# Five sequences instead of four in a hand-ordered two-layer kernel

## The chip, the cores and the metric

The kernel runs on one core of a Trainium2 chip. A core has five engines with their own in-order instruction queues: TensorE (PE), VectorE (DVE), ScalarE (ACT), GpSimd (POOL) and SyncE (SP, which issues DMAs here). They meet only through semaphores. The metric is the device time of one execution in microseconds.

## The reference

32 sequences of 256 tokens of width 128 go through two layers:

```python
x = x + L0_attn(layernorm(x))   # 8 heads: q, k, v normalised and entangled over 3 depths,
                                # 4 circuits: |pattern|^2 -> softmax over the 8 heads -> sqrt
                                # -> weighted sum of v over heads, clipped, then W_out
x = x + L0_ffn(layernorm(x))    # silu(x Wg) * (x Wu), Wd; hidden width 384
x = x + L1_attn(layernorm(x))   # 16 heads of 8, causal softmax over 256 tokens, then Wo
x = x + L1_ffn(layernorm(x))    # 8 experts, each takes its 64 best tokens of a sequence
```

Everything is fp32. The attention of the first layer mixes the heads of one token; that of the second mixes tokens.

## The kernel before, in words

The weights are prepared first. Then a main loop takes the 32 sequences ("batches" below, one sequence each) through everything but the last line, with a batch's 256 tokens as two tiles of 128. After the loop the kernel chooses tokens (top 64 per expert) and runs the experts.

In the main loop the work of one batch is cut into four stages, each written as one Python generator per engine (`vector_a`, `scalar_a`, `tensor_a`, `gpsimd_a` and so on). A `yield` ends a piece.

- **A** (batch b): layernorm of x, q/k/v of the first layer (`tensor_a`), norms of the heads by a power on POOL (L646), and the three entangling steps on VectorE (L502 to L526) with help of ACT (squares, L697) and POOL (L654, L659).
- **C** (batch b - 1): head patterns on VectorE (L550 to L561) and POOL (L666), softmax and square root (ACT L707, L711), then eight products (L626; k = 0 to 7, of which 3 and 7 are on POOL, the rest on VectorE), which PE sums over heads by eight matmuls each against the identity (L744, "sums" below), clip (L634, L635), output projection (L752), x1 (L609).
- **B** (batch b - 2): layernorm of x1 (`vector_norm` on VectorE, `norm_scale` on POOL L455 to L460, `norm_apply` on ACT L464), gates and up projection (L955, L956), down projection (L962), x2, second layernorm, q/k/v of the second layer (L968, L970), copies of k, q and v on ACT (L881 to L886). Then the scores: for each of eight pairs of heads a masked score matmul group (L985, L988, L991; `scores`), minima on VectorE (L795, L796), two exponents on ACT per head (L898, L899; `exponents`), a transpose of three blocks on PE (L1000; `turn`), its copy on ACT (L906; `turned`), and after every four heads the values (L1010, L1012; `values`). ACT copies the result to o_raw (L921).
- **D** (batch b - 3): transposes of o_raw (L1036), division by the sums, output projection, x3, layernorm, router logits and softmax.

PSUM has eight banks: pa (two) serves A and C; pb, pc and pd (four) serve B and D. In pd lie gates and up projection (three banks), the scores (two pairs of heads, all four banks) and D's work (the fourth bank). pb takes q and k and later the transposes of `turn`; pc takes the transposes of B's norms, the down projection, v and later the values.

The order in which an engine runs the pieces of a round is a string per engine. `B2A1B1D1...` means two pieces of B, one of A, one of B, one of D. `together` runs a string for the stages that exist in a round; `sequences` has three rounds to fill, the loop over 29 rounds, and three to drain. Between engines the pieces wait for one another by semaphores that count; waits that the order of pieces on an engine already implies are not written.

Of the kernel before, what the change touches and what calls it, by code (L numbers as in the profile page):

```python
# [15 lines left out]
E = 128  # L16
# [6 lines left out]
H1N, DK = 16, 8  # L23
NPAIR = H1N // 2
# [18 lines left out]
DVE_B_STEPS = 12  # L43
# [2 lines left out]

POOL_ORDER = "B1C1A1C1D1B1A1C1A1C1A2D1A1C1A1"
ACT_ORDER = "B2A1B1D1A1C1A1C1D1B1D1B1C1B7A1B1D1B7C1B3A1B1A1B3C1B16"  # L50
PE_ORDER = "D1B4D1A1D1A1B1D1B1D1B3C2B1C1B2C1B1C1B6C2B1C1B7C1B2C1B6"
DVE_ORDER = "C1B1C1B1C2A1C2A1C1D1C1D1C2B1C1B1D1C1D1C1D1C1B1C1B2C5A1C1D1A1D1C1B2C1A1C1A2C1B1C1A1B1A2B1D1A1C2A1D1A2B1A1C1B1A2C1B1C1"


def build(nc, A, out):
# [8 lines left out]
    with ctx:  # L64
# [8 lines left out]
        def S(name):  # L73
            if name not in sems:
                sems[name] = ctx.enter_context(nc.semaphore(name))
            return sems[name]
# [695 lines left out]
        def vector_b(v, b):  # L772
            count_b[0] = 0
            L = lambda ins: link_b(v, b, ins)
            v.wait_ge(S("x1_ready"), b + 1)
            yield from vector_norm(v, b, 0, x1)
            yield
            v.wait_ge(S("b_tanh"), b + 1)
            yield from L(v.scalar_tensor_tensor(tanh_g[:, :, :], tanh_g[:, :, :], 1.0, pd[:, 0:NCH, 0:256], ALU.add, ALU.mult))
            v.tensor_tensor(hid_t[:, :, :], tanh_g[:, :, :], pd[:, 0:NCH, 256:512], ALU.mult).then_inc(S("b_hid"), 1)  # L780
            yield
            v.wait_ge(S("b_ffn"), b + 1)

            if not (isinstance(b, int) and b == 0):
                v.wait_ge(S("x3_ready"), b)
            yield from L(v.tensor_tensor(x2[:, :, :], x1[:, :, :], pc[:, 256:512].rearrange("p (t n) -> p t n", t=T), ALU.add))
            yield from vector_norm(v, b, 1, x2)
            yield

            for n in range(NPAIR):  # L790
                s = slice(2 * (n % 2), 2 * (n % 2) + 2)
                if n:
                    yield
                v.wait_ge(S("b_s"), NPAIR * b + n + 1)
                v.tensor_reduce(n_max[:, 0, 2 * n:2 * n + 2], pd[:, s, 0:128], AX, ALU.min)  # L795
                v.tensor_reduce(n_max[:, 1, 2 * n:2 * n + 2], pd[:, s, 128:384], AX, ALU.min).then_inc(S("b_m"), 1)  # L796
            assert count_b[0] == DVE_B_STEPS, count_b[0]
            yield

        def vector_d(v, b):  # L800
# [65 lines left out]
        def scalar_b(act, b):  # L866
            act.wait_ge(S("b_rstd"), 2 * b + 1)
            norm_apply(act, x1, rstd_b, shift_b, xn_b, "b_xn")
            yield
            scalar_xnt(act, b, 0)  # L870
            yield
            act.wait_ge(S("b_gu"), b + 1)
            act.activation(tanh_g[:, :, :], pd[:, 0:NCH, 0:256], ACT.Tanh, scale=0.5).then_inc(S("b_tanh"), 1)
            yield
            act.wait_ge(S("b_rstd"), 2 * b + 2)
            norm_apply(act, x2, rstd_b, shift_b, xn_b, "b_xn")
            yield
            scalar_xnt(act, b, 1)
            yield
            act.wait_ge(S("b_qkv"), b + 1)  # L880
            act.activation(k_t[:, :], pb[:, 256:512], ACT.Copy)  # L881
            for r in SEQ[0::4]:
                act.activation(q_m[:, r, :], pb[:, 0:256], ACT.Identity, scale=q_scale[:, r:r + 1]).then_inc(S("b_qk"), 1)  # L883
                yield
            for c in range(2):
                vv = act.activation(v_own[c], pc[:, 256:512].rearrange("p (x y c d) -> p x y c d", y=2, c=2, d=DK)[:, :, :, c, :],  # L886
                                    ACT.Copy)
            vv.then_inc(S("b_v"), 1)

            def exponents(s):  # L890
                n = s // 2
                bank = pd[:, 2 * (n % 2) + s % 2, :]
                if s % 2 == 0:
                    act.wait_ge(S("b_m"), NPAIR * b + n + 1)
                if s >= 3:
                    act.wait_ge(S("b_p_read"), H1N * b + s - 2)
                p = p_raw[:, s % 3, :]
                act.activation(p[:, 0:128], bank[:, 0:128], ACT.Exp, bias=n_max[:, 0, s:s + 1], scale=-1.0)  # L898
                act.activation(p[:, 128:384], bank[:, 128:384], ACT.Exp, bias=n_max[:, 1, s:s + 1], scale=-1.0)\  # L899
                    .then_inc(S("b_e"), 1)  # L900

            def turned(s):
                act.wait_ge(S("b_p_read"), H1N * b + s + 1)
                if s >= 8:
                    act.wait_ge(S("b_pv"), 4 * b + s // 4 - 1)
                act.activation(p_t[:, s % 8, :], pb[:, 0:384], ACT.Copy).then_inc(S("b_pt"), 1)  # L906

            for s in range(H1N):
                yield
                exponents(s)  # L910
                if s:
                    yield
                    turned(s - 1)
            yield
            turned(H1N - 1)
            yield
            act.wait_ge(S("b_pv"), 4 * b + 4)

            if not (isinstance(b, int) and b == 0):
                act.wait_ge(S("b_o9"), b)  # L920
            act.activation(o_raw[:, :], pc[:, :], ACT.Copy).then_inc(S("b_oraw"), 1)  # L921
            yield
# [27 lines left out]
        def tensor_b(pe, b):  # L950
            yield from tensor_xnt(pe, b, 0)
            for c in range(NCH):
                if c:
                    yield
                pe.matmul(pd[:, c, 0:256], w_gate_t[:, c * P:c * P + P], xnt_b[:, :], start=True, stop=True)  # L955
                mm = pe.matmul(pd[:, c, 256:512], w_up_t[:, c * P:c * P + P], xnt_b[:, :], start=True, stop=True)  # L956
            mm.then_inc(S("b_gu"), 1)
# [6 lines left out]
            mm.then_inc(S("b_ffn"), 1)  # L964
            yield
            yield from tensor_xnt(pe, b, 1)
            for k in range(2):
                pe.matmul(pb[:, k * 256:k * 256 + 256], w_l1[:, k * P:k * P + P], xnt_b[:, :], start=True, stop=True)  # L968
            for t in range(T):
                mm = pe.matmul(pc[:, 256 + t * P:384 + t * P], xnt_b[:, t * P:t * P + P], w_l1[:, 256:384], start=True, stop=True)  # L970
            mm.then_inc(S("b_qkv"), 1)

            def on_diagonal(o):
                return o.rearrange("p (a n) -> p a n", n=P)[:, 0:3:2, :]

# [37 lines left out]
                                   skip_group_check=True)  # L1013
                mm.then_inc(S("b_pv"), 1)

            yield
            scores(0)
            yield
            scores(1)
# [264 lines left out]

        def pieces_of(order):

            runs = order.replace("A", " A").replace("B", " B").replace("C", " C").replace("D", " D").split()
            return "".join(r[0] * int(r[1:]) for r in runs)

        def together(eng, stages, at, order):  # L1290
            run = {s: stages[s](eng, at[s]) for s in at}
            for s in pieces_of(order):
                if s in run:
                    next(run[s])

            assert all(next(r, "end") == "end" for r in run.values())

        def sequences(eng, order, **stages):
            together(eng, stages, {"A": 0}, order)
            together(eng, stages, {"A": 1, "C": 0}, order)  # L1300
            together(eng, stages, {"A": 2, "C": 1, "B": 0}, order)
            with eng.Fori(3, B) as b:
                together(eng, stages, {"A": b, "C": b - 1, "B": b - 2, "D": b - 3}, order)
            together(eng, stages, {"C": B - 1, "B": B - 2, "D": B - 3}, order)
            together(eng, stages, {"B": B - 1, "D": B - 2}, order)
            together(eng, stages, {"D": B - 1}, order)

        block = ctx.enter_context(nc.Block())

# [38 lines left out]
        @block.scalar  # L1348
        def _(act):
            setup_scalar_dma(act)  # L1350
            setup_scalar(act)
            act.wait_ge(S("pool_setup"), POOL_SETUP)
            sequences(act, ACT_ORDER, A=scalar_a, C=scalar_c, B=scalar_b, D=scalar_d)
            act.wait_ge(S("experts_in"), EXPERTS_IN)
            with act.Fori(0, NG) as g:
                scalar_experts(act, g)

        @block.tensor
        def _(pe):
            setup_tensor(pe)  # L1360
            sequences(pe, PE_ORDER, A=tensor_a, C=tensor_c, B=tensor_b, D=tensor_d)
            tensor_choose(pe)
            pe.wait_ge(S("b2_spread"), 2)
            with pe.Fori(0, NG) as g:
                tensor_experts(pe, g)

        @block.vector
        def _(v):
# [4 lines left out]
            for name, count in PAIRS_FREE.items():  # L1373
                v.sem_inc(S(name), count)
            v.wait_ge(S("pool_setup"), POOL_SETUP)
            sequences(v, DVE_ORDER, A=vector_a, C=vector_c, B=vector_b, D=vector_d)
            vector_choose(v)
            with v.Fori(0, NG) as g:
                vector_experts(v, g)
# [27 lines left out]
```

## Time and profile before

| | |
|---|---|
| median of 3 runs | 2697.21 us (2695.94 to 2698.38) |
| the profiled execution: time, span | 2696.46 us, 2694.6 us |
| busy: PE, VectorE, ACT, POOL | 2083.0, 1862.8, 1277.8, 1279.2 us |
| mean granted clock of PE | 0.846 |

The span runs from the first to the last instruction. Busy times are averages over the preparation, the main loop and the experts, and say little of any one of them. A granted clock of 1.00 is 2.4 GHz and 0.50 is 1.2 GHz. L numbers are lines of the kernel before.

### The profile page before, as it was taken

How to read it: one execution, taken by the hardware profiler on the slowest of the kernel's cores; microseconds unless marked ns; L12 is line 12 of the kernel's file. 1: busy time of each engine (PE TensorE's matmuls, PEld its weight loads, DVE VectorE, ACT ScalarE, POOL GpSimd, SP SyncE). 2: the span in 40 equal slices, each digit the busy share in tenths (PEclk: the TensorE clock that was granted, in tenths of full speed). 3: DMA queues.
4: the chain of work that ended last, by engine and by line, in shares of the span. 5: the costliest groups of instructions: out<-in, count | busy, mean ns of one | idle time of the engine just before them, and what ended most of it. 6: DMA issues, size and time to landing. Idle time of an engine off the chain costs nothing.

```text
span 2694.6 us, 44970 instructions
## 1 busy us (share of the span) xinstructions
PE 2083.0 (77%) x15068; PEld 1599.3 (59%) x15068; DVE 1862.8 (69%) x3358; ACT 1277.8 (47%) x2925; POOL 1279.2 (47%) x1104
## 2 busy tenths in 40 slices
PE   1377777777777777778888888888888878369999
PEld 0356566566666666666666666666666666247777
DVE  4787777777777887777777777777877773602221
ACT  1145555555555555555555555555555544233332
POOL 2555555555555555555555555555555530273320
PEclk7688888888888888888888888888888887579999
DMA  3000000000000000000000000000000000011110
GB/s 85 2 5 9 8 8 8 8 8 8 8 8 8 8 8 8 8 8 8 8 8 8 8 8 8 8 8 8 8 8 8 6 6 5 23 53 54 55 48 23
DMA packets 64559, 39.31 MB, mean 15 GB/s; under 512 B 9350, under 2 KB 60431, under 8 KB 64528
## 3 DMA queue, kind: packets, MB, share of 16 engines
q1 hardware_dynamic: 54238, 26.30, 3.4%
q0 software_dynamic: 4096, 8.40, 1.2%
q10 hardware_dynamic: 6194, 4.21, 0.6%
q8 instruction: 18, 0.29, 0.0%
q14 instruction: 13, 0.11, 0.0%
HBM read 26.31 MB, written 12.58 MB: 14 GB/s over the span
## 4 chain that ended last, share of the span: by engine, by line
PE 38%; POOL 27%; issue 22%; DVE 9%; ACT 3%; ACTq 1%; POOLq 1%; DVEq 0%; DMA 0%
PE pa L744 13%; POOL arena L654 5%; POOL arena L666 4%; PE pa L1260 4%; POOL arena L458 4%; PE pd L1250 4%; POOL arena L659 3%; POOL arena L455 3%; PE pd L991 3%; PE pd L988 2%; POOL arena L626 2%; PE pb L968 2%; PE pb L1000 2%; PE pd L985 2%; DVE state L526 1%
## 5 line engine op out<-in xcount | busy, mean ns | idle before, releaser
L744 PE MATMUL pa<-ident,arena 128*128 128x128 f32 x4096 | 557.2, 298 | 8.4 <-DVE arena L626 8.2
L744 PEld LDWEIGHTS pa<-ident,arena 128*128 128x128 f32 x4096 | 530.8, 212 | 50.2 <-issue 48.2
L646 POOL TENSOR_TENSOR arena<-arena,neg_half 128x32 f32<-128x32 f32 x64 | 327.0, 5109 | 185.9 <-DVE arena L492 185.9
L906 ACT ACTIVATE arena<-pb 128x384 f32<-128x384 f32 x512 | 251.5, 491 | 318.4 <-PE pb L1000 311.1
L1000 PE MATMUL pb<-ident,arena 128*128 128x128 f32 x1536 | 282.0, 295 | 127.8 <-ACT arena L906 127.1
L455 POOL TENSOR_TENSOR arena<-arena,eps_t 128x2 f32<-128x2 f32 x128 | 80.1, 626 | 566.6 <-DVE arena L770 272.4
L626 DVE TENSOR_TENSOR arena<-arena 128x1024 f32<-128x1024 f32 x192 | 239.8, 1250 | 142.0 <-PE pa L744 73.0
L1000 PEld LDWEIGHTS pb<-ident,arena 128*128 128x128 f32 x1536 | 177.5, 147 | 205.8 <-issue 146.6
L899 ACT ACTIVATE arena<-pd,arena 128x256 f32<-128x256 f32 x512 | 244.2, 477 | 0.0
L626 POOL TENSOR_TENSOR arena<-arena 128x1024 f32<-128x1024 f32 x64 | 136.5, 2133 | 182.9 <-PE pa L744 182.9
L898 ACT ACTIVATE arena<-pd,arena 128x128 f32<-128x128 f32 x512 | 187.6, 366 | 74.8 <-DVE arena L796 65.1
L697 ACT ACTIVATE arena<-state 128x896 f32<-128x896 f32 (+1 forms) x96 | 79.2, 825 | 301.5 <-DVE state L526 198.6
L795 DVE TENSOR_REDUCE arena<-pd 128x2 f32<-128x256 f32 x256 | 107.3, 419 | 157.1 <-PE pd L991 157.0
L522 DVE TENSOR_TENSOR arena<-arena 128x896 f32<-128x896 f32 x64 | 113.5, 1773 | 111.5 <-POOL arena L654 111.5
L1187 POOL DMA_INDIRECT arena<-xn_scratch,arena x128 | 122.0, 953 | 139.6 <-PE pa L1240 75.9
L991 PE MATMUL pd<-arena 32*128 32x256 f32 x1024 | 181.2, 435 | 0.0
L654 POOL TENSOR_TENSOR arena<-state,c_cross 128x448 f32<-128x448 f32 x128 | 172.9, 1372 | 14.3 <-DVE state L526 12.5
L1199 DVE TENSOR_TENSOR arena<-pa,arena 128x512 f32<-128x512 f32 x32 | 22.1, 692 | 221.3 <-PE pa L1260 221.3
L796 DVE TENSOR_REDUCE arena<-pd 128x2 f32<-128x512 f32 x256 | 173.8, 679 | 0.0
L988 PE MATMUL pd<-arena 32*128 32x128 f32 x1024 | 148.8, 372 | 0.0
L556 DVE TENSOR_REDUCE arena<-arena 128x128 f32<-128x2048 f32 x64 | 143.6, 2244 | 0.1
L985 PE MATMUL pd<-mask_qk,ident_b 128*128 128x256 bf16 x512 | 119.1, 322 | 26.9 <-ACT arena L883 26.9
(241 smaller groups left out, 4462.4 us busy)
## 6 DMA issues: line engine op xcount, KB each, us to landing
x_land<-in_L_attn_query SPq DMA_DIRECT2D x32, 128.0 KB, 2.1
arena<-in_L_attn_query SPq DMA_DIRECT2D x32, 128.0 KB, 2.1
x_scratch<-x SPq DMA_DIRECT2D x32, 128.0 KB, 1.8
xn_scratch<-xn_d SPq DMA_DIRECT2D x32, 128.0 KB, 1.8
arena<-x_scratch SPq DMA_DIRECT2D x16, 256.0 KB, 3.0
out_x<-arena SPq DMA_DIRECT2D x16, 256.0 KB, 2.4
w<-in_L_ffn_W ACTq DMA_DIRECT2D x1, 2048.0 KB
arena<-xn_scratch,arena POOLq DMA_INDIRECT x128, 2.5
```

What stands on the lines that cost most here:

```text
L626: return eng.tensor_tensor(wprod[:, k % NWP, :].rearrange("p (j i d) -> p j i d", j=NH, d=HD), amps[:, c, t, :, :].rearrange("p i j -> p j ...
L646: g.tensor_tensor(of_tile(rnorm)[:, :, c], of_tile(ssq)[:, :, c], of_tile(neg_half)[:, :, c], ALU.pow).then_inc(S("a_rnorm"), 1)
L654: ins = g.tensor_tensor(gate_r[:, c, :, :], st[:, 1 - c, :, HD:E], c_cross[:, l, 0:GW].unsqueeze(1).broadcast_to([P, 4, GW]), ALU.mult)
L744: mm = pe.matmul(pa[:, t, c * P:c * P + P], wprod[:, k % NWP, j * 128:j * 128 + 128], ident[:, :], start=(j == 0), stop=(j == NH - 1))
L796: v.tensor_reduce(n_max[:, 1, 2 * n:2 * n + 2], pd[:, s, 128:384], AX, ALU.min).then_inc(S("b_m"), 1)
L898: act.activation(p[:, 0:128], bank[:, 0:128], ACT.Exp, bias=n_max[:, 0, s:s + 1], scale=-1.0)
L899: act.activation(p[:, 128:384], bank[:, 128:384], ACT.Exp, bias=n_max[:, 1, s:s + 1], scale=-1.0)\
L906: act.activation(p_t[:, s % 8, :], pb[:, 0:384], ACT.Copy).then_inc(S("b_pt"), 1)
L985: pe.matmul(on_diagonal(o), ident_b[:, :], mask_qk[:, :, :], start=True, stop=False, skip_group_check=True)
L988: pe.matmul(o[:, 0:128], q_m[rows_of, r, 0:P], k_t[rows_of, 0:P], start=False, stop=True, skip_group_check=True)
L991: mm = pe.matmul(o[:, 128:384], q_m[rows_of, r, P:2 * P], k_t[rows_of, :], start=False, stop=True, skip_group_check=True)
L1000: mm = pe.transpose(pb[:, j * P:j * P + P], p_raw[:, s % 3, j * P:j * P + P], ident[:, :])
```

## The change

Stage B ends after the copies of k, q and v. Its second half, the scores with their minima, exponents, transposes and values, becomes a stage of its own, **E**, which has pieces on PE, ACT and VectorE and none on POOL. In a round E takes batch b - 3, together with D; B stays at b - 2. The loop then needs four rounds to fill and runs 28 times. The four order strings are new: E's pieces come first on PE and ACT, with A and, from the last third of E on, C's sums among them; B and D follow, with the rest of C between.

No PSUM tensor is added or moved, so B of one batch must not write what E of the batch before still reads. Formerly the order of the pieces on an engine saw to that; now four waits are written: ACT's copies of k, q and v wait for E's score matmuls and values, PE's gates wait for E's exponents, PE's q/k/v matmuls wait for E's copies of the transposes.

```diff
-POOL_ORDER = "B1C1A1C1D1B1A1C1A1C1A2D1A1C1A1"
-ACT_ORDER = "B2A1B1D1A1C1A1C1D1B1D1B1C1B7A1B1D1B7C1B3A1B1A1B3C1B16"
-PE_ORDER = "D1B4D1A1D1A1B1D1B1D1B3C2B1C1B2C1B1C1B6C2B1C1B7C1B2C1B6"
-DVE_ORDER = "C1B1C1B1C2A1C2A1C1D1C1D1C2B1C1B1D1C1D1C1D1C1B1C1B2C5A1C1D1A1D1C1B2C1A1C1A2C1B1C1A1B1A2B1D1A1C2A1D1A2B1A1C1B1A2C1B1C1"
+POOL_ORDER = "C1A1C1A1B1C1A4C1D1B1A1C1D1"
+ACT_ORDER = "E6A1E7A1E3A1E1C1E3C1E6C1E5B1A1E2B1A1D1B1C1A1D1B1D1B1C1D1B5"
+PE_ORDER = "E6A1E7A1E12C1E1C1E1C1E1C1B1D1B3D1C1D1C1B1C2D1B1C1D1B1C1"
+DVE_ORDER = "A1C1E1C1E1C1A1C2E1C2E1C1E1C4E1C3A1C2A1C1E1C2B1E1C1B1C2A4C1A2D1C1D1A2C1B1D1B1C1D2B3A2C1A1C1D1C1D1A1D1A1D1C1"
...
             yield from vector_norm(v, b, 1, x2)
-            yield
-
+            assert count_b[0] == DVE_B_STEPS, count_b[0]
+            yield
+
+        def vector_e(v, b):
             for n in range(NPAIR):
...
             act.wait_ge(S("b_qkv"), b + 1)
+
+            if not (isinstance(b, int) and b == 0):
+                act.wait_ge(S("b_s"), NPAIR * b)
+                act.wait_ge(S("b_pv"), 4 * b)
             act.activation(k_t[:, :], pb[:, 256:512], ACT.Copy)
...
             vv.then_inc(S("b_v"), 1)
-
+            yield
+
+        def scalar_e(act, b):
             def exponents(s):
...
+                elif not (isinstance(b, int) and b == 0):
+                    pe.wait_ge(S("b_e"), H1N * b)
                 pe.matmul(pd[:, c, 0:256], w_gate_t[:, c * P:c * P + P], xnt_b[:, :], start=True, stop=True)
...
             yield from tensor_xnt(pe, b, 1)
+
+            if not (isinstance(b, int) and b == 0):
+                pe.wait_ge(S("b_pt"), H1N * b)
             for k in range(2):
...
             mm.then_inc(S("b_qkv"), 1)
-
+            yield
+
+        def tensor_e(pe, b):
             def on_diagonal(o):
...
-            with eng.Fori(3, B) as b:
-                together(eng, stages, {"A": b, "C": b - 1, "B": b - 2, "D": b - 3}, order)
-            together(eng, stages, {"C": B - 1, "B": B - 2, "D": B - 3}, order)
-            together(eng, stages, {"B": B - 1, "D": B - 2}, order)
-            together(eng, stages, {"D": B - 1}, order)
+            together(eng, stages, {"A": 3, "C": 2, "B": 1, "E": 0, "D": 0}, order)
+            with eng.Fori(4, B) as b:
+                together(eng, stages, {"A": b, "C": b - 1, "B": b - 2, "E": b - 3, "D": b - 3}, order)
+            together(eng, stages, {"C": B - 1, "B": B - 2, "E": B - 3, "D": B - 3}, order)
+            together(eng, stages, {"B": B - 1, "E": B - 2, "D": B - 2}, order)
+            together(eng, stages, {"E": B - 1, "D": B - 1}, order)
```

## Rows read from the trace of the kernel before

**Rows 1.** The chain of waits, two rounds: start us, us, what.
```profile
1253.18 0.60 PE pd L985 x2
...
1321.42 0.61 PE pd L985 x2
```

**Rows 2.** Stretches: us, busy (instructions) of PE, weight loads, DVE, ACT, POOL; clock; DMA.
```profile
1247.30:1315.55 68.25, 55.97 (x396) 43.03 (x394) 54.10 (x95) 36.16 (x87) 36.20 (x30) 0.82 0.03 8
...
1253.18:1299.73 46.55, 41.03 (x336) 31.74 (x336) 35.08 (x55) 24.56 (x62) 27.62 (x17) 0.87 0.01 3
...
2250.90:2304.55 53.65, 41.15 (x245) 26.94 (x245) 13.67 (x36) 25.74 (x69) 2.67 (x9) 0.69 0.02 6
```

**Rows 3.** A stretch of 2 us early in the scores, columns as in rows 2.
```profile
1259.30:1261.30 2.00, 2.00 (x11) 2.00 (x11) 1.28 (x3) 0.58 (x1) 0.06 (x2) 0.50 0.00 0
```

**Rows 4.** PE in order of time: sums in the loop, then scores in the drain.
```profile
1263.27 1.95 PE L744 MATMUL pa<-ident,arena 128*128 128x128 f32 x16
...
2272.66 0.39 PE L985 MATMUL pd<-mask_qk,ident_b 128*128 128x256 bf16 x2 [0.84 <-ACT arena L883]
...
2278.04 0.63 PE L985 MATMUL pd<-mask_qk,ident_b 128*128 128x256 bf16 x2
...
2282.42 0.63 PE L985 MATMUL pd<-mask_qk,ident_b 128*128 128x256 bf16 x2
...
2293.65 0.38 PE L985 MATMUL pd<-mask_qk,ident_b 128*128 128x256 bf16 x2
...
2296.39 0.38 PE L985 MATMUL pd<-mask_qk,ident_b 128*128 128x256 bf16 x2
```

**Rows 5.** A stretch of 2 us in the drain's scores, columns as in rows 2.
```profile
2286.00:2288.00 2.00, 2.00 (x21) 1.01 (x13) 0.00 (x0) 0.84 (x3) 0.00 (x0) 0.50 0.00 0
```

**Rows 6.** The stretch of C's first pieces on VectorE, columns as in rows 2.
```profile
1294.36:1316.51 22.15, 13.66 (x82) 9.34 (x74) 21.64 (x48) 11.73 (x29) 11.77 (x18) 0.83 0.07 22
```

**Rows 7.** VectorE in order of time: start us, us, instruction, idle before and releaser.
```profile
1258.48 1.21 DVE L626 TENSOR_TENSOR arena<-arena 128x1024 f32<-128x1024 f32 x1
...
1275.96 1.94 DVE L522 TENSOR_TENSOR arena<-arena 128x896 f32<-128x896 f32 x1 [1.10 <-POOL arena L654]
1277.82 0.41 DVE L795 TENSOR_REDUCE arena<-pd 128x2 f32<-128x256 f32 x1
1278.16 0.68 DVE L796 TENSOR_REDUCE arena<-pd 128x2 f32<-128x512 f32 x1
```

**Rows 8.** ACT in order of time, columns as in rows 7.
```profile
1249.37 1.28 ACT L711 ACT_TABLE_LOAD   x1
1250.66 0.72 ACT L711 ACTIVATE arena<-arena,tiny 128x512 f32<-128x512 f32 x1
...
1288.59 0.49 ACT L906 ACTIVATE arena<-pb 128x384 f32<-128x384 f32 x1
1288.96 0.38 ACT L898 ACTIVATE arena<-pd,arena 128x128 f32<-128x128 f32 x1
1289.21 0.49 ACT L899 ACTIVATE arena<-pd,arena 128x256 f32<-128x256 f32 x1
```

**Rows 9.** POOL in order of time, columns as in rows 7.
```profile
1263.48 3.87 POOL L646 TENSOR_TENSOR arena<-arena,neg_half 128x16 f32<-128x16 f32 x1
1270.80 2.02 POOL L626 TENSOR_TENSOR arena<-arena 128x1024 f32<-128x1024 f32 x1 [3.45 <-PE pa L744]
1272.77 3.09 POOL L654 TENSOR_TENSOR arena<-state,c_cross 128x448 f32<-128x448 f32 x2
...
1286.00 1.99 POOL L659 TENSOR_TENSOR arena<-arena 128x448 f32<-128x448 f32 x1
...
1296.09 1.08 POOL L455 TENSOR_TENSOR arena<-arena,eps_t 128x2 f32<-128x2 f32 x1 [8.11 <-DVE arena L770]
...
1297.40 1.56 POOL L458 TENSOR_TENSOR arena<-arena,neg_half 128x2 f32<-128x2 f32 x1
...
1312.52 0.19 POOL L455 TENSOR_TENSOR arena<-arena,eps_t 128x2 f32<-128x2 f32 x1 [5.69 <-DVE arena L829]
...
1312.94 0.78 POOL L458 TENSOR_TENSOR arena<-arena,neg_half 128x2 f32<-128x2 f32 x1
```

More of the change, by code:

```diff
@@ L796, in vector_b @@
                 v.tensor_reduce(n_max[:, 1, 2 * n:2 * n + 2], pd[:, s, 128:384], AX, ALU.min).then_inc(S("b_m"), 1)
-            assert count_b[0] == DVE_B_STEPS, count_b[0]
             yield
@@ L908, in scalar_b @@
             for s in range(H1N):
-                yield
+                if s:
+                    yield
                 exponents(s)
@@ L1014, in values @@
                 mm.then_inc(S("b_pv"), 1)
-            yield
             scores(0)
@@ L1285, in pieces_of @@
         def pieces_of(order):
-            runs = order.replace("A", " A").replace("B", " B").replace("C", " C").replace("D", " D").split()
+            runs = order.replace("A", " A").replace("B", " B").replace("C", " C").replace("D", " D").replace("E", " E").split()
             return "".join(r[0] * int(r[1:]) for r in runs)
         def together(eng, stages, at, order):
-            run = {s: stages[s](eng, at[s]) for s in at}
+            run = {s: stages[s](eng, at[s]) for s in at if s in stages}
             for s in pieces_of(order):
@@ L1352, in _ @@
             act.wait_ge(S("pool_setup"), POOL_SETUP)
-            sequences(act, ACT_ORDER, A=scalar_a, C=scalar_c, B=scalar_b, D=scalar_d)
+            sequences(act, ACT_ORDER, A=scalar_a, C=scalar_c, B=scalar_b, E=scalar_e, D=scalar_d)
             act.wait_ge(S("experts_in"), EXPERTS_IN)
@@ L1360, in _ @@
             setup_tensor(pe)
-            sequences(pe, PE_ORDER, A=tensor_a, C=tensor_c, B=tensor_b, D=tensor_d)
+            sequences(pe, PE_ORDER, A=tensor_a, C=tensor_c, B=tensor_b, E=tensor_e, D=tensor_d)
             tensor_choose(pe)
@@ L1375, in _ @@
             v.wait_ge(S("pool_setup"), POOL_SETUP)
-            sequences(v, DVE_ORDER, A=vector_a, C=vector_c, B=vector_b, D=vector_d)
+            sequences(v, DVE_ORDER, A=vector_a, C=vector_c, B=vector_b, E=vector_e, D=vector_d)
             vector_choose(v)
```

## The prediction

> **What bounds the kernel now.** I read these views, in this order.
>
> First the chain of waits in the middle of the main loop. It repeats to a few hundredths: the first score matmul of a batch starts at 1253.18 and that of the next at 1321.42 [rows 1]. A round of the loop is thus 68.24 us; 29 rounds are 1979 of the span of 2694.6.
>
> Then the stretches. In a round PE is busy 56 us and VectorE 54 [rows 2], so no engine fills it. What ties rounds together is a ring: PSUM tensors pd, pb and pc pass from the projections of one batch (gates, down projection, q/k/v) to its scores and back to the next batch's projections. Its score part, from the first score matmul to the transposes of o_raw, took 46.55 us [rows 2], the rest 21.69. In the last but one round, where only that ring and stage D run, the ring took 53.65 [rows 2]. So about 14.6 us of a round are the ring waiting while engines, in their written order, work on A and C. That is what an order can win; the ring alone and VectorE's 54 us are two floors that nearly agree.
>
> Third the clock. PE was granted half speed (1.2 of 2.4 GHz) in six 2 us stretches in a row, the last of them shown [rows 3], though it was busy through most of them: score matmuls alone did not lift it there. Where the scores run almost alone, a pair of heads takes 4.38 us at half speed (2278.04 to 2282.42) and 2.74 at full speed (2293.65 to 2296.39) [rows 4]; some 13 of those 32 us were at half ([rows 5], one of six such stretches).
>
> Fourth the rows of VectorE, ACT and POOL for prices [rows 6 to 9].
>
> **The change part by part.** No arithmetic is added or removed. The waits added (b_s, b_pv on ACT; b_e, b_pt on PE) name events that are over when they are reached: ACT copies k at the end of a round whose scores ended in its middle, and PE reaches the gates after values(3). I cost them at nothing; issuing four semaphore instructions is hidden behind the wait on b_xnts and on b_qkv. If the cover were gone they would cost as much as the longest handover, some 0.05 us each.
>
> What changes is the order, so I lay one steady round out, with time 0 at the first score matmul of batch b-3. Two stages follow each other.
>
> *Score stage (E with A and the first half of C).* VectorE decides at full clock. Before, it did C's first twenty pieces (L550 to L582) in one stretch of 22.15 us with hardly any idle [rows 6]; by the lengths in it, 5.3 us belong to other stages, so C's pieces are 16.8. Now A's statistics and square sums and B's first statistics (about 2.0) and eight minima (0.41 + 0.68, overlapping, 1.0 each [rows 7]) join them: 26.8. It starts 0.7 behind time 0 (x1 of the round before) and waits 0.8 for the second scores: the eighth minimum ends at 28.3, the seventh 2.6 earlier at 25.7. Then ACT does an exponent, a copy and an exponent (0.37 to 0.74 each [rows 8]), 1.75 together, and loads the square-root table (1.28) and takes the root (0.72) [rows 8]: 29.45. At half clock PE decides: first minimum at 2.2, six pairs of 4.38 [rows 4], a minimum of 1.0, then the same 3.75: 33.2. The trace of before has no such stage, so these are the two bounds. The stage has fewer dense sums (L744) in it than before, and in the scores-only stretch the clock was at half for about 45% of the time [rows 4, 5]; I take the middle, 31.3.
>
> *Second stage (B, D, the rest of C and A).* POOL's queue decides; it has to do these in order. VectorE's first product k=0 (1.15) [rows 7] and B's second statistics (0.15): 32.6. norm_scale of B, whose first add waits behind the second product (1.08, then 0.2, 0.8, 0.2 [rows 9]): 2.2, 34.8. Product k=3 on POOL 2.05 and the second power 3.87 [rows 9]: 40.7. The two L654 multiplies 3.09 [rows 9]: 43.8. L522 on VectorE beside POOL 1.94 [rows 7]: 45.7. Then, queued behind it, the reciprocal of D, product k=5 and o_n, 1.9: 47.6; here PE, which waits with D's second transposes, has had four sums and the gates done. L524 and L526, 1.05 each: 49.7. L654 again 3.09, product k=7 2.02 [rows 9]: 54.8. norm_scale of D and of B, 1.45 each without a block (0.2 and 0.8 of it are rows [rows 9]): 57.7. L659 1.99 [rows 9]: 59.7. On VectorE L524, a clip and the router's maximum and difference, 1.05 + 1.25: 62.0. On ACT the router's exponent, the copy of k and the first scaled q, 0.9: 62.9, and the next score matmul starts. Some 18 handovers at 0.03 add 0.5: **a round of 63.4 us**. PE's own list ends its q/k/v matmuls at about 61.5, so it is half a microsecond behind the decider.
>
> norm_scale's first add took 1.08 us at 1296.09, ending with VectorE's L554, and 0.19 at 1312.52 [rows 9]: POOL waits for some VectorE work. The Trainium skill, SBUF — State Buffer, section "SBUF: two separate sides", calls the shared VectorE/GpSimd ports an exclusive lock, held for a whole instruction where VectorE reads two SBUF tensors. The trace agrees at that add; the rule speaks against this change, as POOL's list now runs beside VectorE's two-input work: by the rows as counted here the round is 63.4, by the rule at its full price the 66.3 of a rival below.
>
> *The ends.* There are 35 rounds as before (3 + 29 + 3, now 4 + 28 + 3). The last one gains a score stage alone, 31.9 us where it ran alone before (2272.66 [rows 4] to 2304.55, the end of the drain stretch of [rows 2]); the third round and the drain get shorter by most of that. I take a loss of 8 us, between 0 and 20.
>
> *Sum.* 29 x (68.24 - 63.4) = 140, less 8 = 132. The profiled execution took 2696.46; minus 132 is 2564. The median shown, 2697.21, lies 0.75 higher: **2565 us**.
>
> **The rivals.**
> - *Full clock in the whole score stage.* For it: that stage holds q/k/v of A and eight groups of transposes, and the scores ran their last five pairs at full speed even alone [rows 4]. Round 61.55; 29 x 6.69 - 8 = 186; 2511 us.
> - *Half clock in the whole score stage.* For it: [rows 3]. Round 65.3; 29 x 2.94 - 8 = 77; 2620 us.
> - *POOL and VectorE block each other more.* In the second stage two norm_scales stand where VectorE has two-input work; each can take 0.9 more for the add and another 0.8 for the power (1.56 for 0.78 [rows 9]), of which I count 2.9 in all with product k=7. Round 66.3; 29 x 1.94 - 8 = 48; 2649 us. Against it: where norm_scale met VectorE's small work it was not held [rows 9]. This is the lock of the Trainium skill's page above, taken at its full price.
> - *The ring is as long as before.* The banks are the same, so E of one batch still cannot overlap B of the next; if what leaves the score part comes back in the other, the round stays 68.24 and only the ends count: 2705 us. Against it: eight sums and their waits stood in the 46.55 us, and of these only three remain ahead of the last values.
> - *Slower: half clock in the second stage too.* PE now has about 27 us of full-speed work there (eight sums of 1.9 [rows 4], the rest gates, down projection, projections) in 29 us, with some 4 us of waits to give. With the score stage at half as well (65.3), a quarter of this work at half clock brings the round to 68; a third, 9 us less 4 of slack, to 70.3: 2697 + 29 x 2.06 + 8 = 2765 us. For it: [rows 3], PE at half though busy. Against it: in that same round the sums themselves ran at 1.95 per sixteen [rows 4].
>
> **How the numbers follow.** Forecast 0.42, full clock 0.15, half clock 0.18, POOL 0.10, ring as before 0.05, slower 0.10. The forecast alone is good to a microsecond per round, 2535 to 2595. The range takes in both clock cases and the POOL case and leaves the two last and the edges: 2500 to 2655. About 0.2%, some 5 us, is what a measurement of this kernel can tell from no change. Faster: the first four, less 0.02 for their far ends, 0.83. Slower: the last two, less a little, 0.14. Same: 0.03.
>
> **What would show it.** First score matmul to first score matmul about 63.4, the score part (to the o_raw transposes) near 41 instead of 46.55. In the score stage VectorE without long idle, and if there is idle ahead of the minima, with a granted clock of 0.50 beside it. ACT's root near 31 behind the first scores. In the second stage POOL nearly without gaps from norm_scale to L659, and VectorE's L522 waiting for L654. The router's exponent directly ahead of the copy of k. I am wrong if PE's sums show 2.8 us per sixteen, if PE waits long at values(3) for the last copy (which stands behind B's normalisation and A's first square on ACT), or if the added waits show up as releasers.

## The result and the profile after

The changed kernel takes 2623.29 us (median of 8 runs, 2615.3 to 2625.6) where the kernel before took 2697.67 beside it: ratio 0.972, interval 0.971 to 0.973. That is 74 us less, where the forecast (2565 us) was 132 less; it lies in the range.

First the page of the changed kernel: busy time, share and instructions of each engine, and the granted clock in 40 equal slices, in tenths.

```profile
PE 2091.4 (80%) x15068; PEld 1595.9 (61%) x15068; DVE 1921.0 (73%) x3358; ACT 1277.8 (49%) x2925; POOL 1263.6 (48%) x1104
...
PEclk9977787888788878887888788878887888589999
```

The engines run the same numbers of instructions as before; VectorE is busy 58 us longer with them (1862.8 then), POOL 16 us less. In the clock a pattern stands out: three slices at 0.8, one at 0.7, again and again. The copies of o_raw (L929 now) are 64.71, 64.71, 64.75 and 68.65 us apart, in a cycle of four from the fourth round on. From the first to the 30th copy is 1911.5 us, 65.91 a round, against 1979.9 and 68.27 before. So 68.4 us of the gain lie in 29 rounds. The rest of the span went from 714.7 to 710.2: what is ahead of the first copy grew by 18.4 us, what is behind the 30th shrank by 22.9.

The stretches that answer to [rows 2], same columns: a common round from first score matmul to first score matmul, its score part, the long round just before it, and the drain's last ring.

```profile
1243.55:1308.31 64.76, 52.43 (x396) 39.85 (x394) 55.17 (x93) 36.17 (x87) 35.52 (x29) 0.87 0.03 8
1243.55:1285.69 42.14, 35.09 (x266) 24.13 (x264) 36.29 (x60) 28.50 (x70) 21.32 (x14) 0.80 0.02 6
1174.73:1243.55 68.82, 58.76 (x394) 45.54 (x395) 57.31 (x96) 36.22 (x87) 36.09 (x31) 0.78 0.03 8
2180.66:2231.26 50.60, 38.62 (x244) 25.22 (x244) 13.58 (x36) 24.95 (x67) 2.67 (x9) 0.76 0.02 6
```

The score part fell from 46.55 to 42.14 us. The long round differs from the common one in its clock, 0.78 for 0.87, and in PE's busy time, which is 6.3 us longer for the same matmuls.

PE in order of time, the end of the long round and then the common one (L1001 first score matmul, L1051 transposes of o_raw, L1055 D's second transposes, L953 transposes of B's normalised x, L982 q and k; start us, us, instruction, idle before and releaser):

```profile
1222.99 0.47 PE L1055 MATMUL pd<-ident,arena 128*128 128x128 f32 x1 [2.38 <-DVE arena L808]
1223.47 3.21 PE L744 MATMUL pa<-ident,arena 128*128 128x128 f32 x16
...
1226.96 1.95 PE L744 MATMUL pa<-ident,arena 128*128 128x128 f32 x16
...
1236.60 0.47 PE L953 MATMUL pc<-ident,xn_b 128*128 128x128 f32 x1 [1.82 <-ACT xn_b L464]
...
1239.49 2.05 PE L982 MATMUL pb<-arena,w_l 128*128 128x256 f32 x4
...
1243.55 0.38 PE L1001 MATMUL pd<-mask_qk,ident_b 128*128 128x256 bf16 x2
...
1285.69 0.60 PE L1051 MATMUL pd<-ident,arena 128*128 128x128 f32 x4
...
1291.78 0.33 PE L1055 MATMUL pd<-ident,arena 128*128 128x128 f32 x1 [2.52 <-DVE arena L808]
...
1308.31 0.39 PE L1001 MATMUL pd<-mask_qk,ident_b 128*128 128x256 bf16 x2
```

In the long round PE waits 2.38 us for o_n, and sixteen sums behind it take 3.21 us where the next sixteen take the 1.95 of [rows 4]; then it waits 1.82 for B's x, and q and k take 2.05, for 1.11 in the common round. The granted clock at these places, columns as in [rows 2] (the first stretch lies in the scores of the common round and answers to [rows 3], the last in its wait for o_n):

```profile
1274.00:1276.00 2.00, 2.00 (x20) 1.16 (x20) 1.86 (x6) 1.98 (x3) 0.47 (x2) 0.50 0.00 0
1224.00:1226.00 2.00, 2.00 (x11) 2.00 (x11) 2.00 (x2) 2.00 (x4) 0.86 (x1) 0.50 0.00 0
...
1240.00:1242.00 2.00, 2.00 (x8) 1.67 (x7) 2.00 (x6) 0.22 (x1) 0.00 (x0) 0.50 0.00 0
1290.00:1292.00 2.00, 0.22 (x2) 0.22 (x3) 2.00 (x5) 0.00 (x0) 0.00 (x0) 1.00 0.00 0
```

Half clock follows on the waits in the long round; after the wait of 2.52 us in the common round it does not come.

The first of these stretches costs more than PE's own time. VectorE waits 0.29 us for D's output projection (L1060), so its clip L634 begins just after POOL's product (1228.26 to 1230.27) and not just before it. VectorE in the long round, then in the common one:

```profile
1228.55 2.00 DVE L634 TENSOR_SCALAR arena<-arena 128x512 f32<-128x512 f32 x1
...
1296.97 0.42 DVE L634 TENSOR_SCALAR arena<-arena 128x512 f32<-128x512 f32 x1
```

VectorE, ACT and POOL of the common round, answering to [rows 7 to 9] (L798 minima, L946 the router's exponent, L886 copy of k):

```profile
1273.62 0.68 DVE L798 TENSOR_REDUCE arena<-pd 128x2 f32<-128x512 f32 x1
...
1280.99 0.97 DVE L512 TENSOR_TENSOR arena<-arena,state 128x448 f32<-128x448 f32 x1 [2.31 <-ACT arena L697]
...
1288.12 1.94 DVE L522 TENSOR_TENSOR arena<-arena 128x896 f32<-128x896 f32 x1 [1.10 <-POOL arena L654]
...
1304.45 1.53 DVE L524 TENSOR_TENSOR arena<-arena 128x896 f32<-128x896 f32 x1 [1.68 <-POOL arena L659]
```

```profile
1272.39 1.28 ACT L711 ACT_TABLE_LOAD   x1
1273.69 0.72 ACT L711 ACTIVATE arena<-arena,tiny 128x512 f32<-128x512 f32 x1
...
1307.16 0.21 ACT L946 ACTIVATE arena<-arena 128x16 f32<-128x16 f32 x1 [1.58 <-DVE arena L836]
1307.51 0.39 ACT L886 ACTIVATE arena<-pb 128x256 f32<-128x256 f32 x1
```

```profile
1275.91 1.08 POOL L455 TENSOR_TENSOR arena<-arena,eps_t 128x2 f32<-128x2 f32 x1 [1.53 <-DVE arena L770]
1276.95 1.18 POOL L456 TENSOR_TENSOR arena<-arena,minus_one 128x2 f32<-128x2 f32 x1
1278.21 1.03 POOL L458 TENSOR_TENSOR arena<-arena,neg_half 128x2 f32<-128x2 f32 x1
...
1281.43 3.28 POOL L646 TENSOR_TENSOR arena<-arena,neg_half 128x16 f32<-128x16 f32 x1
1284.68 3.33 POOL L654 TENSOR_TENSOR arena<-state,c_cross 128x448 f32<-128x448 f32 x2
...
1293.93 3.15 POOL L654 TENSOR_TENSOR arena<-state,c_cross 128x448 f32<-128x448 f32 x2 [4.83 <-DVE state L526]
...
1299.23 0.18 POOL L455 TENSOR_TENSOR arena<-arena,eps_t 128x2 f32<-128x2 f32 x1
1299.37 0.18 POOL L456 TENSOR_TENSOR arena<-arena,minus_one 128x2 f32<-128x2 f32 x1
1299.64 0.71 POOL L458 TENSOR_TENSOR arena<-arena,neg_half 128x2 f32<-128x2 f32 x1
...
1301.11 1.11 POOL L456 TENSOR_TENSOR arena<-arena,minus_one 128x2 f32<-128x2 f32 x1
```

With time 0 at 1243.55, the eighth minimum ends at 30.75 and the root at 30.86, and 33.90 later the next scores start. The reader sees POOL held: the add (L455), the multiplication by -1 (L456) and the power (L458) of norm_scale took 1.08, 1.18 and 1.03 us beside VectorE's work on two tensors, 0.18, 0.18 and 0.71 where VectorE was not at such work when they began.

### The profile page after: what moved, and what is told of

Same layout as the page of the kernel before. It is cut to its first block, busy times and chain, and to the rows that moved or that the text cites. A ratio compares the mean times of both kernels' runs of the same rounds, so it can differ in the third digit from the quotient of the medians.

```text
span 2621.7 us, 44827 instructions
## 1 busy us (share of the span) xinstructions
PE 2091.4 (80%) x15068; PEld 1595.9 (61%) x15068; DVE 1921.0 (73%) x3358; ACT 1277.8 (49%) x2925; POOL 1263.6 (48%) x1104
## 4 chain that ended last, share of the span: by engine, by line
POOL 38%; issue 33%; PE 17%; DVE 8%; ACT 2%; ACTq 1%; POOLq 1%; DVEq 0%; DMA 0%
POOL arena L646 10%; POOL arena L654 6%; POOL arena L666 4%; PE pa L1275 4%; PE pd L1265 4%; POOL arena L626 4%; POOL arena L458 4%; POOL arena L455 3%; POOL arena L456 3%; POOL arena L659 2%; DVE arena L524 1%; POOL arena L1202 1%; PE pd L1293 1%; PE pc L1293 1%; PE pb L1016 1%
## 5 line engine op out<-in xcount | busy, mean ns | idle before, releaser
L744 PE MATMUL pa<-ident,arena 128*128 128x128 f32 x4096 | 538.1, 290 | 30.6 <-DVE arena L626 27.6
L646 POOL TENSOR_TENSOR arena<-arena,neg_half 128x32 f32<-128x32 f32 x64 | 277.9, 4343 | 461.2 <-DVE arena L492 461.2
L1016 PE MATMUL pb<-ident,arena 128*128 128x128 f32 x1536 | 355.7, 354 | 144.8 <-ACT arena L913 108.0
L1016 PEld LDWEIGHTS pb<-ident,arena 128*128 128x128 f32 x1536 | 211.2, 175 | 317.7 <-ACT arena L906 178.3
L654 POOL TENSOR_TENSOR arena<-state,c_cross 128x448 f32<-128x448 f32 x128 | 206.8, 1635 | 153.1 <-DVE state L526 151.9
L626 DVE TENSOR_TENSOR arena<-arena 128x1024 f32<-128x1024 f32 x192 | 228.7, 1205 | 11.5 <-ACT arena L711 6.7
L455 POOL TENSOR_TENSOR arena<-arena,eps_t 128x2 f32<-128x2 f32 x128 | 80.4, 628 | 270.7 <-DVE arena L487 117.3
L1007 PE MATMUL pd<-arena 32*128 32x256 f32 x1024 | 196.4, 467 | 0.0
L798 DVE TENSOR_REDUCE arena<-pd 128x2 f32<-128x512 f32 x256 | 174.0, 680 | 0.0
L666 POOL TENSOR_TENSOR arena<-arena,state 128x1024 f32<-128x1024 f32 x64 | 134.2, 2098 | 54.1 <-DVE arena L550 54.1
L1004 PEld LDWEIGHTS pd<-arena 32*128 32x128 f32 x1024 | 98.9, 236 | 76.4 <-issue 76.4
L1245 ACT ACTIVATE arena<-pd,b 128x512 f32<-128x512 f32 x128 | 88.0, 687 | 108.8 <-PE pd L1265 108.3
```

Of the source, the lines that this page charges most:

```text
L626: return eng.tensor_tensor(wprod[:, k % NWP, :].rearrange("p (j i d) -> p j i d", j=NH, d=HD), amps[:, c, t, :, :].rearrange("p i j -> p j ...
L646: g.tensor_tensor(of_tile(rnorm)[:, :, c], of_tile(ssq)[:, :, c], of_tile(neg_half)[:, :, c], ALU.pow).then_inc(S("a_rnorm"), 1)
L654: ins = g.tensor_tensor(gate_r[:, c, :, :], st[:, 1 - c, :, HD:E], c_cross[:, l, 0:GW].unsqueeze(1).broadcast_to([P, 4, GW]), ALU.mult)
L666: g.tensor_tensor(prod4(t, 2), over_j(q_both[:, t, :]), over_i(state[:, 0, t, 1, :]), ALU.mult).then_inc(S("a_third"), 1)
L744: mm = pe.matmul(pa[:, t, c * P:c * P + P], wprod[:, k % NWP, j * 128:j * 128 + 128], ident[:, :], start=(j == 0), stop=(j == NH - 1))
L1004: pe.matmul(o[:, 0:128], q_m[rows_of, r, 0:P], k_t[rows_of, 0:P], start=False, stop=True, skip_group_check=True)
```

## The experiments

The interval of each ratio to the kernel before is in brackets.

**The waits alone.** The kernel before, its order untouched, with the four waits added.

```diff
...
+                act.wait_ge(S("b_s"), NPAIR * b)
+                act.wait_ge(S("b_pv"), 4 * b)
...
+                    pe.wait_ge(S("b_e"), H1N * b)
...
+                pe.wait_ge(S("b_pt"), H1N * b)
```

> The kernel before, with its old orders and four stages, and only the four written waits added. Theory (they name events that are over when they are reached): 2697 us within 5 us, rounds of 68.2 to 68.3. Rival (the waits themselves cost, and hide part of the new order's gain): slower by 29 rounds times up to 0.2 us, 2703 us or more, with a wait on the copies or on the gates in the trace.

Measured: 2696.82 us, 1.000 [0.999, 1.001], rounds of 68.25 in the mean, as the theory had it. The waits cost nothing; all of the change is the order.

**PE's wait for o_n, filled in two ways.** Once with work: sum k=4 ahead of D's second transposes. Once with 14 dummy matmuls whose results nothing uses, at the same place.

```diff
-PE_ORDER = "...B1D1B3D1C1D1C1B1C2D1..."
+PE_ORDER = "...B1D1B3C1D2C1B1C2D1..."
```
```diff
+            for _ in range(14):
+                pe.matmul(pb[:, 384:512], ident[:, :], w_qkv_t[:, 0:128], start=True, stop=True)
             pe.wait_ge(S("b_on"), b + 1)
```

> The changed kernel; on PE the sum k=4 stands ahead of D's second transposes instead of behind them. Nothing else. Theory (every fourth round is 68.65 instead of 64.71 because PE waits 2.4 to 2.5 us for o_n there, is then granted half the clock, and is late to the end of the round): the wait shrinks below 1 us, all rounds are 64.7 or a little less, about 28 us in all, 2595 us. Rival (the long rounds come from the clock in the score stage, or POOL alone sets the round): the long rounds stay and the time is within 8 us of 2623.

> The changed kernel with 14 matmuls of 128 columns added on PE ahead of D's second transposes, results unused; order as it is. It fills the 2.5 us wait with about 1.6 us of work at full clock and shortens nothing else. Theory (the clock after that wait is the cause): no half clock after the gates, rounds of 64.7 throughout, 2595 us. Rival (it is the order of the pieces, not the clock: e2 gains because the down projection and later sums start earlier): no gain here, 2623 us or some more.

Measured: 2625.33 us, 0.974 [0.972, 0.975], and 2618.24 us, 0.970 [0.969, 0.972]. The reordered sum only moved the long rounds: 64.95, 67.41, 65.61 in a cycle of three from the twelfth on; its theory had them all at 64.7. The dummy matmuls removed them: 64.85 from the seventh round on, 30 us less over 29 rounds, as the theory had it for the rounds. But 24 us of this went in the drain, 118.9 us from the 30th to the 32nd copy of o_raw instead of 94.7: its scores ran at half clock there.

```profile
2133.00:2137.00 4.00, 3.33 (x16) 1.87 (x14) 1.02 (x2) 2.39 (x8) 0.00 (x0) 0.50 0.00 0
2141.00:2145.00 4.00, 3.33 (x16) 1.89 (x15) 1.02 (x2) 2.06 (x6) 0.00 (x0) 0.50 0.00 0
```

**Dummy matmuls in the score stage.** In PE's waits there, none at o_n. Ahead of the first ones PE also waits for ACT's copy of v, since they write its bank.

```diff
             def turn(s):
+                if s == 0:
+                    pe.wait_ge(S("b_v"), b + 1)
+                if s < 2:
+                    for _ in range((9, 4)[s]):
+                        pe.matmul(pc[:, 0:128], ident[:, :], w_qkv_t[:, 0:128], start=True, stop=True)
...
+                if n in (5, 6):
+                    for _ in range(4):
+                        pe.matmul(pd[:, 2 * (n % 2), 0:128], ident[:, :], w_qkv_t[:, 0:128], start=True, stop=True)
...
                 turn(s)
+                if s == 2:
+                    for _ in range(18):
+                        pe.matmul(pc[:, 0:128], ident[:, :], w_qkv_t[:, 0:128], start=True, stop=True)
```

> The changed kernel with matmuls of 128 columns added in the score stage, results unused: 9 and 4 ahead of the first two transposes, 18 ahead of A's transposes, where PE waits, and 4 each in front of two score groups. Theory (half clock in about half of the score stage costs the round what the prediction's two bounds say): more stretches at 1.00 there, VectorE's two waits for scores (1.19 and 1.26 us) shrink, the square root comes up to 2 us earlier, 1 to 2 us per round, 2565 to 2595 us. Rival (the score stage is set by VectorE's own list or by ACT at either clock, or the added matmuls cost what they give): 2623 us within 10 us, or slower.

Measured: 2604.40 us, 0.965 [0.964, 0.967], between theory and rival. The score stage from its first matmul to the end of the root, the second stage, and two stretches in that, columns as in [rows 2]:

```profile
1290.26:1319.89 29.63, 27.43 (x251) 20.44 (x251) 27.57 (x49) 22.27 (x58) 11.78 (x8) 1.00 0.03 9
1319.89:1355.11 35.22, 29.41 (x221) 27.29 (x221) 28.54 (x46) 13.75 (x31) 24.09 (x23) 0.90 0.03 7
...
1336.00:1338.00 2.00, 0.73 (x4) 0.73 (x5) 2.00 (x3) 0.00 (x0) 0.00 (x0) 0.55 0.00 0
1338.00:1340.00 2.00, 2.00 (x11) 2.00 (x11) 1.97 (x3) 2.00 (x4) 0.58 (x1) 0.50 0.00 0
```

At full clock the stage ends at 29.63; the forecast's bound for full clock was 29.45. But the second stage took 35.22: PE waited 3.39 us for o_n, and half clock followed. The round is 64.85 again, from the sixth on.

**Two steps of POOL's queue.** The forecast let POOL's queue decide the second stage. If so, shortening it shortens the round.

```diff
-DVE_ORDER = "...E1C2B1E1C1B1C2A4..."
+DVE_ORDER = "...E1C2B2E1C3A4..."
```
```diff
-ACT_ORDER = "...E6C1E5B1A1E2B1..."
+ACT_ORDER = "...E6C1E4A1E1B1E2B1..."
...
-            for c in (slice(0, 16), slice(16, 24)):
+            def power(c):
                 g.tensor_tensor(of_tile(rnorm)[:, :, c], of_tile(ssq)[:, :, c], of_tile(neg_half)[:, :, c],
                                 ALU.pow).then_inc(S("a_rnorm"), 1)
-                yield
+            power(slice(0, 16))
+            yield
...
             for l in range(1, DEPTH):
+                if l == 2:
+                    power(slice(16, 24))
+                    yield
```

> Undoes one part of the order: B's second statistics stand ahead of the eighth minimum and of VectorE's products (which read two tensors), so that norm_scale of B no longer meets those products on POOL. In the changed kernel that norm_scale took 3.6 us and ended 35.95 us into the round, where the forecast had 2.2 and 34.8. If POOL being held beside VectorE's products is what the second stage lost (theory), norm_scale takes about 1.5 us again, ends about 34.3, and each round gets 1 to 1.5 us shorter: 29 x 1.2 = 35 us, about 2588, ratio to the kernel before 0.959. If the clock of TensorE sets the length of the round (rival), the norm_scale is shorter but the rounds stay at 64.7 and 68.6 and the time within 8 us of 2623, ratio 0.972.

> Moves the second power on POOL (3.3 us) behind the first two multiplies L654 into the 4.8 us in which POOL idles, and on ACT the first square ahead of the normalised x, since VectorE waited 2.3 us for it ahead of L512. If POOL's queue decides the second stage, as the forecast laid it out (theory), L654 ends about 3 us earlier and the round gets 2 to 3 us shorter: 29 x 2.3 = 67 us, about 2556, ratio 0.948. If PE's clock decides (rival), POOL is early, the time saved turns up as idle time of POOL ahead of norm_scale of D, and the time stays within 10 us of 2623, ratio 0.972.

Measured: 2682.69 us, 0.993 [0.991, 0.996], and 2656.04 us, 0.985 [0.983, 0.987]. Both are slower than the changed kernel, by 59 and 33 us; neither the theory nor the rival had that. Of the first: one round, a stretch of its scores, then POOL in order of time.

```profile
1066.36:1134.67 68.31, 59.45 (x394) 45.36 (x395) 56.84 (x94) 35.62 (x87) 36.03 (x30) 0.78 0.03 8
```
```profile
1084.00:1086.00 2.00, 2.00 (x7) 1.37 (x6) 1.60 (x3) 0.78 (x3) 0.00 (x0) 0.50 0.00 0
```
```profile
1098.28 0.19 POOL L455 TENSOR_TENSOR arena<-arena,eps_t 128x2 f32<-128x2 f32 x1
1098.42 1.17 POOL L456 TENSOR_TENSOR arena<-arena,minus_one 128x2 f32<-128x2 f32 x1
1099.67 1.56 POOL L458 TENSOR_TENSOR arena<-arena,neg_half 128x2 f32<-128x2 f32 x1
1101.31 0.55 POOL L460 TENSOR_TENSOR arena<-arena 128x2 f32<-128x2 f32 x1
```

norm_scale was not freed: it now stands behind the first power and still meets the products, 3.6 us as before. And the round is of the long kind, at 0.78. The second kernel has both kinds: 64.53 us at a clock of 0.87, 68.59 at

```profile
1120.47:1189.06 68.59, 58.88 (x394) 45.60 (x395) 58.55 (x96) 36.29 (x88) 37.67 (x31) 0.78 0.03 8
```

nearly in turn, where the changed kernel has one long round in four; the first has about four in five. The mean rounds are 67.61 and 66.84, for 65.91. Where the second stage had the clock that it has in a common round, 0.96, both edits shortened it, 33.49 and 33.68 us for 33.90. The second stage of one such round of each:

```profile
1235.20:1268.69 33.49, 28.72 (x237) 25.99 (x230) 27.23 (x43) 13.87 (x31) 24.86 (x23) 0.95 0.03 8
...
1219.94:1253.62 33.68, 28.66 (x238) 25.93 (x230) 29.09 (x46) 13.89 (x31) 25.44 (x23) 0.96 0.03 8
```

That these edits cost time through the clock is read from such rows; the next runs test it.

**The clock held up.** Four kernels with dummy matmuls: in the score stage and at o_n; the same with both edits of POOL's queue; then with 6 and 7 more in PE's waits for a copy of the transposed exponents and for B's normalised x, again without and with the two edits.

```diff
                 pe.wait_ge(S("b_e"), H1N * b + s + 1)
+                if s == 13:
+                    for _ in range(6):
+                        pe.matmul(pd[:, 0, 0:128], ident[:, :], w_qkv_t[:, 0:128], start=True, stop=True)
...
+            if n == 1:
+                for _ in range(7):
+                    pe.matmul(pb[:, 384:512], ident[:, :], w_qkv_t[:, 0:128], start=True, stop=True)
             pe.wait_ge(S("b_xn"), 4 * b + 2 * n + 2)
```

> The dummy matmuls of both earlier runs together (their results are used by nothing): in the score stage and ahead of D's second transposes, so that PE does not wait idle at either place. If half clock is what the prediction left out in its round (theory), the clock is 1.00 in both stages and the round is that of the forecast's full-clock terms plus the 1.8 us by which POOL and VectorE held each other: 61.55 + 1.8 = 63.4. 29 x (65.9 - 63.4) = 73 us less, of which the drain may give back 20: 2550 to 2575, ratio 0.945 to 0.955. If what POOL and VectorE cost each other sets the round whatever the clock (rival), the rounds stay at 64.7 and the time is 2595 to 2610, ratio 0.965.

> The three preceding edits in one kernel: statistics first, second power late, dummy matmuls in both places. If each of the costs is real and they lie one behind the other (theory), the round is 63.4 - 1.2 - 2.3 = 59.9, 29 x 6 = 174 us less, of which the drain gives back 20: about 2470, ratio 0.916. If VectorE's own work, about 54 us of a round, and the ring of PSUM tensors bind from about 61 us on (first rival), about 2505, ratio 0.929. If the rounds settle at 64.85 again, as they did under two different edits (second rival), 2600, ratio 0.964.

> The kernel with dummy matmuls in both stages had a round of 62.2 us wherever the clock stayed at 1.00, and 62.2 to 65.2, 64.03 in the mean, because a wait of PE of 1.5 us (for a copy of the exponents) or 1.7 us (for the normalised x of B) was followed by half clock in some rounds. Here dummy matmuls, whose results are used by nothing, stand in these two waits too. If half clock is what still separates the round from 62.2 (theory), every round is 62.2: 29 x (64.03 - 62.2) = 53 us less than 2587, about 2534, ratio to the kernel before 0.940. If the short rounds only pay back what the long ones lost, a wait that moves from one to the next (rival), the mean stays near 64.0 and the time near 2587, ratio 0.959.

> The same four places with dummy matmuls, and the statistics first and the second power late. If at full clock these two edits are worth what the forecast's chain through POOL's queue gives them, 1.2 + 2.3 us a round (theory), the round is 62.2 - 3.5 = 58.7: 29 x 3.5 = 100 us less than with the four fillers alone, ratio 0.903 if that one is at 0.940. If VectorE, busy 57.5 of 64 us in the kernel with all three edits, and PE with its dummy matmuls bind first (rival), the round is the shortest seen there, 62.8, and the time within 20 us of the kernel with the four fillers alone.

| dummy matmuls in | order | us | ratio | mean round |
|---|---|---|---|---|
| none | changed kernel | 2623.29 | 0.972 | 65.91 |
| two stages | changed kernel | 2587.17 | 0.959 [0.958, 0.961] | 64.03 |
| two stages | both edits | 2578.91 | 0.956 [0.955, 0.958] | 63.76 |
| four waits | changed kernel | 2570.33 | 0.953 [0.952, 0.955] | 63.53 |
| four waits | both edits | 2548.93 | 0.945 [0.943, 0.946] | 62.78 |

With two stages filled, the time lies between the theory (2550 to 2575) and the rival (2595 to 2610); with both edits on top it is none of the three named. Rounds of 63.54 us stand beside some of 65 in the first, 62.8 beside 65.6 in the second: PE's waits of 1.50 and 1.73 us were still followed by half clock in some rounds.

With four waits filled nearly every round is the same, at full clock. A stretch of a round's length of each of the last two kernels, and their chains that ended last, by engine:

```profile
1328.20:1391.76 63.56, 60.53 (x527) 51.41 (x527) 55.31 (x95) 36.20 (x87) 35.77 (x30) 1.00 0.03 8
```
```profile
POOL 38%; issue 33%; PE 18%; DVE 8%; ACT 1%; ACTq 1%; POOLq 1%; DVEq 0%; DMA 0%
```
```profile
1290.00:1352.80 62.80, 60.32 (x534) 51.39 (x526) 56.28 (x95) 35.99 (x86) 37.55 (x30) 1.00 0.03 8
```
```profile
PE 33%; DVE 27%; POOL 21%; issue 12%; ACT 6%; ACTq 1%; DVEq 1%; POOLq 0%; DMA 0%
```

So the changed order's round at full clock is 63.55 us, and half clock costs it 65.91 - 63.53 = 2.4 a round: 69 us in all, of which 53 show (the drain takes 110.6 us with the dummy matmuls, 94.7 without). In the second stage the dummy matmuls cost the loop nothing: it took 33.92 us with them, 33.90 in a common round without. The theory of 62.2 was wrong: that was read from copy of o_raw to copy of o_raw, which moves within its round with the clock; from first score matmul to first score matmul the shortest round of that kernel was 63.54. At full clock the two edits of POOL's queue gain 0.75 a round, 21 us, where alone they lost 59 and 33. It is much less than 3.5; the round is the 62.8 that the rival named: the chain no longer runs mostly through POOL but through PE and VectorE.

**Only in the loop.** The last of these without the dummy matmuls in the rounds written out around the loop.

```diff
-            for _ in range(14):
+            for _ in range(0 if isinstance(b, int) else 14):
```

The other places have the same condition.

> The kernel with all edits and dummy matmuls in four places, but without the dummy matmuls in the rounds written out ahead of and behind the loop. In the drain nothing hides them: from the 30th to the 32nd copy of o_raw the kernel with them took 110.6 us, the changed kernel 94.7. If the dummy matmuls there cost only their own time (theory), the drain is 95 us again and the time 2549 - 16 = 2533, ratio 0.939. If they also kept the clock up for the scores of the drain (rival), those run at half clock, the drain is 110 us or longer, and the time 2545 to 2560.

Measured: 2542.14 us, 0.943 [0.942, 0.945], the fastest kernel here. The rounds stay at 62.79. The drain took 100.1 us, between theory and rival: part of its scores ran at half clock again (0.82 granted in the drain, 0.97 with the dummy matmuls).

## Why the prediction was partly right

- **The added waits** at nothing: shown, by the run with them alone.
- **The score stage**, taken at 31.3 between 29.45 and 33.2: 30.86 in the common and in the long round shown, 29.6 at full clock, as the runs with dummy matmuls in this stage show. The working of VectorE's 26.8 us of pieces and the exponents behind them held to 0.2 us; the half clock in it costs 1.2 us, not 1.85.
- **The second stage** is the term that was mis-sized: 32.1 forecast, 33.9 measured, the same with the clock at 1.00 (in the kernel with four filled waits the root ends at 29.64, 33.92 ahead of the next scores). POOL's queue decided as laid out: L522 waits for L654, L524 for L659, the router's exponent stands directly ahead of the copy of k. The three norm_scales, priced at 2.2 + 2.9, took 3.6 + 4.0. The second power, 3.28 for 3.87, and the last L659, 1.13 for 1.99, gave 1.5 of that back; VectorE's last L524, 1.53 for 1.05, and four L654, 6.5 for 6.2, make up the rest of the 1.8. The rival in which POOL and VectorE block more was thus right on the mechanism: the norm_scales took 2.5 more, for its price of 2.9. This is read from the rows; no run freed norm_scale. The Trainium skill, SBUF — State Buffer, section "SBUF: two separate sides", says of the ports that VectorE and POOL share that whichever of a VectorE instruction with two SBUF inputs and a POOL instruction starts first holds the pair for its whole instruction; this trace agrees, with 1.03 to 1.18 us beside such work for 0.18 to 0.71 without.
- **Full clock in the second stage** was the step that failed. The forecast took PE's sums there at full clock throughout and gave a quarter of its work at half clock to the slower rival. Half clock comes there in one round of four: 37.96 us instead of 33.90. First D's attention output is 0.4 us late; the clip L634 then meets POOL's product, D's statistics are 2.0 late, and L659 behind their norm_scale 1.2. Then PE is late with the router's logits (VectorE waits 0.99 for L1070) and with q, k and v (ACT's copy of k waits 1.79 for L984): 1.2 + 1.0 + 1.8 make up the 4.06. Mean cost 1.0 a round. That half clock is behind the long rounds is shown by the dummy matmuls at o_n, which removed them; the parts are read from the rows. The trace of before had half clock outside the scores too, columns as in [rows 2]:

```profile
1299.00:1305.00 6.00, 4.83 (x18) 3.67 (x15) 5.96 (x8) 1.88 (x5) 4.48 (x7) 0.50 0.00 0
```

- The sum: 29.6 + 33.9 + 1.2 + 1.0 = 65.7, against 63.4 forecast and 65.9 measured. That the rival with half clock in the whole score stage gave 2620 us is luck: its score stage was to take 33.2 us and took 30.86, and the rest of the loss lies in the second stage, which that rival took as forecast.
- **The ends**: a loss of 8 forecast, a gain of 4.5 measured. What is ahead of the first copy of o_raw grew by 18.4 us, but from the 30th copy to the 31st, where A is gone and C only ends, it took 44.13 us instead of 63.89, and to the 32nd 50.60 instead of 53.44.
- Uncounted, and hidden: behind the root ACT loads the exponent's table again and copies, so that A's first square is late and VectorE waits 2.31 us ahead of L512. POOL is busy until after that anyway.
- **Of the signs named**, POOL is not without gaps: it idles 4.83 us for VectorE's L526, which the working's own L522 to L526 imply. The score part was 42.1, not 41. And of the signs of being wrong one came: sums above 2.8 us per sixteen, 3.21 in the long round.

What stays open: why the long round is one in four, and what norm_scale would give if it were freed. Of the 0.75 us that the two edits gain at full clock, the rows above give some 0.4 to the statistics and 0.2 to the power.

## What to carry to other kernels

Where PE's clock falls behind its waits, test an order with that taken out: fill PE's waits with matmuls of no use and read the round at 1.00. Edits that shorten the deciding queue can lose as long as the clock moves (59 and 33 us here, one by one) and gain once it is held (21 us together). And when work of POOL is moved beside two-input work of VectorE, price its small steps also at what such a step took when held, not only at what it took alone.

## What the runs showed of the hardware that was not expected

- Waits of 1.8 and 2.4 us of a PE that was otherwise busy were followed by half clock, and in some rounds a wait of 2.5 us was not. Dummy matmuls in four places where PE waits held the clock at 1.00 in every round of the loop. The Trainium skill, TensorE: Matmul & The Clock Gate, section "Part 1: The HAM clock gate", says "the default state is throttled, and activity releases the throttle"; these runs agree, 0.78 and 0.87 in a round without them, 1.00 with them.
- Two different kernels, dummy matmuls at o_n alone and in the scores alone, settled at the same round of 64.85 us, though one had its half clock in the scores and the other behind o_n.
- A one-input clip of VectorE that began just after a product of POOL took 2.00 us, for 0.42 when it began just before it.
- Dummy matmuls are not free where nothing hides them: the drain took 110.6 us at a clock of 0.97 with them, 100.1 at 0.82 without.
